# Edge counts kept in fp32 at the place of their logarithms, and turned there block by block

**Trace summary.** The page is one execution under the profiler, slowest core; times in us unless marked ns, Lnnn a source line. Parts: engine busy times, 40 slices in busy tenths (PEclk is TensorE's granted clock), DMA queues, the critical chain, the costliest instruction groups (busy, mean ns, idle before and its releaser), DMA issues.

```text
span 1221.4 us, 20820 instructions
## 1 busy us (share of the span) xinstructions
PE 1092.0 (89%) x7873; PEld 916.4 (75%) x7873; DVE 1016.5 (83%) x1739; ACT 651.5 (53%) x1080; POOL 160.4 (13%) x155
## 2 busy tenths in 40 slices
PE   4888649988988998799999989999979999999996
PEld 1544536666666666599999989999978888788885
DVE  7788789999999999887586499999987765277864
ACT  0544878998998999722301256766622322232431
POOL 3000000000000000010009021111510006231111
PEclk9899669999999999989999999999989999999998
DMA  3011120110202020453323711202132123335111
GB/s 137 14 52 62 47 84 29 57 59 27 85 1 85 1 90 1 133 192 113 102 87 135 253 56 43 78 1 96 44 138 87 40 65 127 113 116 210 62 66 48
DMA packets 39858, 98.94 MB, mean 81 GB/s; under 512 B 4467, under 2 KB 17147, under 8 KB 39765
## 3 DMA queue, kind: packets, MB, share of 16 engines
q1 hardware_dynamic: 39766, 97.66, 23.1%
HBM read 70.74 MB, written 26.90 MB: 80 GB/s over the span
## 4 chain that ended last, share of the span: by engine, by line
PE 46%; DVE 34%; issue 12%; ACT 4%; DVEq 1%; DMA 1%; POOL 1%; SPq 0%; POOLq 0%; ACTq 0%
PE psum L882 14%; PE psum L965 13%; DVE R L1491 12%; PE psum L993 9%; DVE R L1479 7%; DVE R L1621 5%; DVE R L1631 5%; PE psum L680 3%; DVE et_lo L1648 1%; PE psum L946 1%; PE psum L930 1%; PE psum L782 1%; ACT LC L1099 1%; PE psum L976 1%; DVE LC L1355 1%
## 5 line engine op out<-in xcount | busy, mean ns | idle before, releaser
L823 PE MATMUL psum<-ident,R 128*128 128x128 f32 (+3 forms) x1200 | 159.3, 281 | 50.2 <-ACT R L1114 49.8
L823 PEld LDWEIGHTS psum<-ident,R 128*128 128x128 f32 (+3 forms) x1200 | 129.2, 143 | 91.9 <-ACT R L1114 73.9
L1491 DVE CUSTOM_DVE_ANT_0 R<-R,LC 128x1250 f32<-128x1250 f32 x120 | 175.5, 1464 | 0.0
L1114 ACT ACTIVATE R<-R,row_max 128x1250 f32<-128x1250 f32 x120 | 161.4, 1345 | 4.9 <-DVE row_max L1491 3.6
L837 PE MATMUL psum<-R 128*64 128x256 f32 (+3 forms) x1200 | 149.2, 388 | 0.0
L1130 ACT COPY R<-psum 128x1280 f32<-128x1280 f32 x120 | 143.4, 1195 | 2.4 <-PE psum L823 2.1
L882 PE MATMUL psum<-w_hi,x1T_hi 128*128 128x256 f32 (+1 forms) x480 | 136.3, 284 | 2.2 <-issue 1.6
L882 PE MATMUL psum<-w_lo,x1T_hi 128*128 128x256 f32 (+1 forms) x480 | 135.3, 282 | 0.0
L882 PE MATMUL psum<-w_hi,x1T_lo 128*128 128x256 f32 (+1 forms) x480 | 135.1, 282 | 0.0
L1926 POOL TENSOR_TENSOR rstd<-rstd,minus_half 128x1 f32<-128x1 f32 (+1 forms) x40 | 32.0, 800 | 732.2 <-DVE rstd L1504 732.2
L1479 DVE SCALAR_TENSOR_TENSOR R<-R 128x1250 f32<-128x1250 f32 x80 | 122.1, 1527 | 0.9 <-DMA R<-rows_spill 0.9
(11 more groups left out here) (220 smaller groups left out, 2616.8 us busy)
## 6 DMA issues: line engine op xcount, KB each, us to landing
R<-rows_spill SPq DMA_DIRECT2D x20, 625.0 KB, 5.2
rowbuf<-rows_spill SPq DMA_DIRECT2D x14, 625.0 KB, 5.2
lc_spill<-LC SPq DMA_DIRECT2D x9, 625.0 KB
LC<-lc_spill SPq DMA_DIRECT2D x9, 625.0 KB, 5.8
res_spill<-colbuf SPq DMA_DIRECT2D x36, 128.0 KB, 2.9
R<-res_spill SPq DMA_DIRECT2D x9, 512.0 KB, 3.6
R<-in_x_dram SPq DMA_DIRECT2D x1, 3456.0 KB
res_spill<-R SPq DMA_DIRECT2D x9, 384.0 KB
```

The costliest lines, as they stand in the source:

```text
L823: last = e.transpose(turn0[r % 2][0:m, s, 0:n_dst], ring[0:n_dst, r % RING0, s * P:s * P + m], ident[0:n_dst, 0:n_dst])
L1114: e.activation(ring[0:m, r % RING0, :], ring[0:m, r % RING0, :], ACT.Exp, bias=row_max[0:m, r % RING:r % RING + 1], scale=-1.0, accum_out= ...
L1491: e.tensor_tensor_reduce(slot, slot, LC[0:m, i, :], 1.0, MIN_CEILING, ALU.add, ALU.min, row_max[0:m, r % RING:r % RING + 1]).then_inc(S.le ...
```

**Starting point.**

| what | value |
|---|---|
| median of 3 runs | 1224.68 us (1222.66 to 1225.66) |
| profiled execution, its own time | 1223.14 us |
| its span | 1221.4 us |
| busy over the span | PE 1092.0, DVE 1016.5, ACT 651.5, POOL 160.4 us |
| 17.0 to 60.0 us | DVE busy 33.7 of 43.0 us |
| 60.0 to 127.7 us | DVE busy 59.7 of 67.7 us |
| 127.7 to 163.4 us | PE 19.2, DVE 27.2, ACT 32.2 us busy of 35.7; granted clock 0.64 |
| idle of DVE ahead of leaky0 (L1479) for the DMA of rows | 0.9 us in all |
| 200.0 to 499.0 us | PE 266.2, DVE 299.0, ACT 278.9 us busy of 299.0; granted clock 0.99 |

**Computes.**

```python
src = concatenate([_s, _d, _loop]); dst = concatenate([_d, _s, _loop])   # sorted by dst
ft = einsum('nhd,od->nho', hv, W)
a1 = sum(ft * attn_l, -1); a2 = sum(ft * attn_r, -1)
e = leaky_relu(a1[src] + a2[dst], 0.2)
m = segment_max(e, dst);  w = exp(e - m[dst])
alpha = w / max(segment_sum(w, dst)[dst], 1e-16)
agg = segment_sum(alpha[:, :, None] * ft[src], dst)
out = relu(agg + einsum('nhd,od->nho', hv, W_res))
x = layernorm(x + out)        # then the second network, over the same edges
```

**Change tried.** CT becomes LC itself: counts are added up in fp32 at the place where their logarithms will stand, and the scratch of the count moves to R1. The memset that clears the counts goes from 6250 to 12500 fp32 words a partition. There is no widening. A tile k of rows and its mirror, the columns of k in the rows above it, are turned together (2k+1 blocks), from the last tile to the first, and Ln writes them back in place in two instructions. In the first pair of heads layer 0 takes the tiles from the last to the first; three masks and three negates stay ahead of the rows or between the logarithms, and the other seven masks (DVE) and negates (ACT) stand between rows 1 to 8. The rows of heads 1 and 2 are loaded as soon as the edges are counted.

```diff
-        CT = view(R1, 0, [NT, N], U16)
-        turned = [view(R1, NT * N // 2 + b * NT * P, [NT, P]) for b in range(2)]
-        assert NT * N // 2 + 2 * NT * P <= R1.shape[1]
+        CT = LC
         edge_at = [0]
 ...
         def edge_view(shape, dt=F32, parts=P):
-            ap = view(LC2, edge_at[0], shape, dt, parts)
+            ap = view(R1, edge_at[0], shape, dt, parts)
             n = 1
 ...
             edge_at[0] += n if dt in (F32, I32) else (n + 1) // 2
-            assert edge_at[0] <= NT * N
+            assert edge_at[0] <= RING * N
             return ap
 ...
+        def unit_tiles0(n):
+            return unit_tiles(U - 1 - n if n < U else n % U)
+
         def rows0(n):
-            g, u = divmod(n, U)
-            return [(h, i) for h in (2 * g, 2 * g + 1) for i in unit_tiles(u)]
+            g = n // U
+            return [(h, i) for h in (2 * g, 2 * g + 1) for i in unit_tiles0(n)]
+
+
+        def turn_place(s, down):
+            if s < 2:
+                first = (0, 3) if s == 0 else (0, 6)
+                return psum[:, first[down]:first[down] + (2 if first[down] == 6 else 3), :]
+            first = 4 * (s % 2) + 2 * down
+            return psum[:, first:first + 2, :]
+
+        def turn_sum(s, down):
+            return turn_place(s, down).rearrange("p a b -> p (a b)")
+
+        TURNS = 2 * NT - 1
 ...
             load_row0(0)
-            e.wait_ge(S.counts_turned, NT)
-            e.wait_ge(S.lc, NT)
+            e.wait_ge(S.counted, 1)
             load_row0(1)
 ...
             e.wait_ge(S.counted, 1)
-            for k in range(NT):
+            e.wait_ge(S.rowsT, 2 * NP)
+            for s in range(NT):
+                k = NT - 1 - s
                 m = rows[k]
-                b = k % 2
-                e.wait_ge(S.wide_dve, k + 1)
-                e.wait_ge(S.wide_act, k + 1)
-                if k >= 2:
-                    e.wait_ge(S.lc_ln, k - 1)
-                for i in range(NT):
-                    last = e.transpose(banks[4 * b + i // 4][0:m, (i % 4) * P:(i % 4) * P + rows[i]],
-                                       turned[b][0:rows[i], i, 0:m], ident[0:rows[i], 0:rows[i]])
+                if s in (1, 2):
+                    e.wait_ge(S.lc_ln, 2 * s - 1)
+                elif s > 2:
+                    e.wait_ge(S.lc_ln, 2 * (s - 2) + 1 if s > 3 else 2)
+                for j in range(k + 1):
+                    last = e.transpose(turn_sum(s, 0)[0:m, j * P:j * P + rows[j]], CT[0:rows[j], j, k * P:k * P + m],
+                                       ident[0:rows[j], 0:rows[j]])
                 last.then_inc(S.counts_turned, 1)
+                if s > 2 and k:
+                    e.wait_ge(S.lc_ln, 2 * (s - 2) + 2)
+                for j in range(k):
+                    last = e.transpose(turn_sum(s, 1)[:, j * P:j * P + m], CT[0:m, k, j * P:(j + 1) * P],
+                                       ident[0:m, 0:m])
+                if k:
+                    last.then_inc(S.counts_turned, 1)
 ...
             def use0(n, sources):
-                g, u = divmod(n, U)
-                w = sum(rows[i] for i in unit_tiles(u))
+                g = n // U
+                w = sum(rows[i] for i in unit_tiles0(n))
                 for s in sources:
 ...
                     e.wait_ge(S.agg_kept, n)
-                for j, (at, m) in enumerate(cols_of(unit_tiles(n % U))):
+                for j, (at, m) in enumerate(cols_of(unit_tiles0(n))):
                     last = e.transpose(banks[7][0:m, j * P:(j + 1) * P], aggT[:, b, at:at + m],
 ...
-            e.wait_ge(S.lc_ln, NT)
-            e.wait_ge(S.terms0, 2)
+            e.wait_ge(S.terms0, 3)
             shares = [range(0, 4), range(4, 7), range(7, NT)]
 ...
-            def widen(k):
-                m = rows[k]
-                if k >= 2:
-                    e.wait_ge(S.counts_turned, k - 1)
-                e.copy(turned[k % 2][:, HT:NT - 1, 0:m], CT[:, HT:NT - 1, k * P:k * P + m])
-                e.copy(turned[k % 2][0:last_rows, NT - 1:NT, 0:m],
-                       CT[0:last_rows, NT - 1:NT, k * P:k * P + m]).then_inc(S.wide_act, 1)
-
             def negate(k):
                 m = rows[k]
-                e.wait_ge(S.lc, k + 1)
+                e.wait_ge(S.lc, NT - k)
                 e.mul(LC[0:m, k, :], LC[0:m, k, :], -1.0).then_inc(S.lc_neg, 1)
-            e.wait_ge(S.counted, 1)
-            widen(0)
-            for k in range(NT):
+            neg_at = {2: NT - 1, 4: NT - 2, 7: NT - 3}
+            for s in range(NT):
+                k = NT - 1 - s
                 m = rows[k]
-                if k + 1 < NT:
-                    widen(k + 1)
-                if k >= 2:
-                    negate(k - 2)
-                e.wait_ge(S.counts_turned, k + 1)
-                e.activation(LC[0:m, k, :], psum[0:m, 4 * (k % 2):4 * (k % 2) + 3, :].rearrange(
-                    "p a b -> p (a b)")[:, 0:N], ACT.Ln, bias=tiny[0:m, :], scale=2.0).then_inc(S.lc_ln, 1)
-
-            for k in range(NT - 2, NT):
-                negate(k)
+                e.wait_ge(S.counts_turned, min(2 * s + 2, TURNS))
+                e.wait_ge(S.diag, s + 1)
+                e.activation(LC[0:m, k, 0:k * P + m], turn_sum(s, 0)[0:m, 0:k * P + m], ACT.Ln, bias=tiny[0:m, :],
+                             scale=2.0).then_inc(S.lc_ln, 1)
+                if k:
+                    e.activation(LC[:, 0:k, k * P:k * P + m], turn_sum(s, 1)[:, 0:k * P].rearrange(
+                        "p (j d) -> p j d", d=P)[:, :, 0:m], ACT.Ln, bias=tiny[:, :], scale=2.0).then_inc(S.lc_ln, 1)
+                if s in neg_at:
+                    negate(neg_at[s])
+
             e.activation(diag_ln[:, 0:NT - 1], diag_count[:, 0:NT - 1], ACT.Ln, bias=2.0, scale=2.0)
 ...
             def keep_agg0(n):
-                w = sum(rows[i] for i in unit_tiles(n % U))
+                w = sum(rows[i] for i in unit_tiles0(n))
                 e.wait_ge(S.used0, n + 1)
 ...
             def keep_turned0(n):
-                g, u = divmod(n, U)
+                g, u = n // U, unit_tiles0(n)[0] // 2
                 turned_ = banks[7][:, 0:XW].rearrange("p (t c) -> p t c", t=2)
 ...
-            e.wait_ge(S.res_out, 16 * NT)
+            neg_after = {2: NT - 4, 3: NT - 5, 4: NT - 6, 5: NT - 7, 6: NT - 8, 7: NT - 9, 8: NT - 10}
             for r in range(ROWS0):
 ...
                 exp0(r)
+                if r in neg_after:
+                    negate(neg_after[r])
+                if r == 8:
+                    e.wait_ge(S.res_out, 16 * NT)
                 if r:
 ...
-            def widen(k):
-                if k >= 2:
-                    e.wait_ge(S.counts_turned, k - 1)
-                e.tensor_copy(turned[k % 2][:, 0:HT, 0:rows[k]],
-                              CT[:, 0:HT, k * P:k * P + rows[k]]).then_inc(S.wide_dve, 1)
+            def count_loops(k):
+                m = rows[k]
+                if k < NT - 1:
+                    e.wait_ge(S.diag, NT - 1 - k)
+                e.tensor_tensor_reduce(colbuf[0:m, 0:m], CT[0:m, k, k * P:k * P + m], ident[0:m, 0:m], 1.0, 0.0,
+                                       ALU.mult, ALU.add, diag_count[0:m, k:k + 1]).then_inc(S.diag, 1)
 ...
                 m = rows[k]
-                e.wait_ge(S.lc_ln, k + 1)
+                e.wait_ge(S.lc_ln, 2 * (NT - 1 - k) + 1)
                 e.scalar_tensor_tensor(out=LC[0:m, k, :], in0=LC[0:m, k, :], scalar=NO_EDGE_FACTOR, in1=LC[0:m, k, :],
-                                       op0=ALU.mult, op1=ALU.min)
-                if k:
-                    e.wait_ge(S.lc, k)
-                e.tensor_tensor_reduce(colbuf[0:m, 0:m], CT[0:m, k, k * P:k * P + m], ident[0:m, 0:m], 1.0, 0.0,
-                                       ALU.mult, ALU.add, diag_count[0:m, k:k + 1]).then_inc(S.lc, 1)
+                                       op0=ALU.mult, op1=ALU.min).then_inc(S.lc, 1)
             e.wait_ge(S.counted, 1)
-            widen(0)
-            for k in range(NT):
-                if k + 1 < NT:
-                    widen(k + 1)
-                if k:
-                    mask(k - 1)
-            mask(NT - 1)
+            for k in reversed(range(NT)):
+                count_loops(k)
 ...
                 e.wait_ge(S.leaky0, r + 1)
+                if n < U:
+                    e.wait_ge(S.lc_neg, NT - i)
                 if r >= RING:
 ...
             e.wait_ge(S.ft, NT * KT)
-            e.wait_ge(S.lc, NT)
-            for b in range(2):
-                e.memset(turn0[b][96:P, NT - 1, :], 0.0).then_inc(S.terms0, 1)
             e.tensor_scalar(att_part0, att[:, :, :], 1.0 - SLOPE, None, ALU.mult).then_inc(S.terms0, 1)
-            e.wait_ge(S.terms0, 3)
+            mask(NT - 1)
+            mask(NT - 2)
+            e.wait_ge(S.terms0, 1)
             leaky0(0)
             leaky0(1)
-            e.wait_ge(S.diag_ln, 1)
-            e.tensor_scalar(diag_ln[:, 0:NT - 1], diag_ln[:, 0:NT - 1], -1.0, None, ALU.mult)
```

(24 more changed lines are left out.)

**Estimate beforehand.** The prediction took counting, the ring of rows and their logarithms to be paced by DVE. It summed +5.3 us less 2 to 3 to +2 to +3 on 1224.7, and predicted 1226.5 us, range 1219 to 1230.

**After the run.** About level: a run takes 0.3% less time than it did.

| what | before | after |
|---|---|---|
| median | 1224.89 us (1222.03 to 1228.10, 18 runs) | 1222.30 us (1217.75 to 1225.48, 18 runs) |
| ratio, after to before | | 0.997, 95% interval 0.9958 to 0.9983 |
| profiled execution, its own time and span | 1223.14, 1221.4 us | 1217.92, 1216.2 us |
| last count added to the counts (end) | 127.7 us | 132.5 us |
| first minimum (least0(0), start) | 163.4 us | 148.9 us |

The change made the kernel 0.3% faster: 3.7 us by the ratio, which compares all executions, and 2.6 us by the medians. In what follows a short execution of the changed kernel is one of at most 1219.4 us, and a long one is any other.

A forecast was written before the change was run, and what follows sets the result against it.

The forecast's parts named there:

- end of the count: Start of the kernel: POOL's doubled memset makes the whole count begin 5.3 us later, with nothing behind it to absorb that.
- from there to the first minimum: Logarithms after the count: least0(0) needs the second negate only and starts 13 to 15 us earlier on the old axis.
- from there to the last minimum: Rows of layer 0: seven masks (10.2 us), 0.5 small work, about 1.9 wait added; 0.9 us DMA idling gained.
- DVE's casts wait for POOL's clearing, and the count carries the delay to the end: Kernel start: DVE's edge-list casts seem held while POOL writes, so the count begins 5.3 us later, unabsorbed.
- The first logarithm can start some 4.4 us in, 19 blocks at 0.23 us: After the count: PE turns 19 blocks at 0.23 us each before the first Ln, some 4.4 us.
- Ln pairs of 2.4, 2.6, 2.3, 2.1 and 1.8 us: Logarithm stage: Ln times of tiles 9 to 5, which with two negates and waits precede the first minimum.
- Seven masks of 1.46 us, 0.5 us of small work, 1.9 us of wait go into the row stream: Rows: masks (10.2 us), small work and the wait for the last Ln's PSUM move into DVE's full row stream.
- The strongest way to the other side was that the casts are not held: Kernel start, rival: casts not held by POOL, or no longer than now, leaving only the gain, 1220.5 us; chance of faster 0.17.

The follow-up runs named there:

- long trace: Second trace of the changed kernel, from a rerun with nothing else changed; the traced execution took 1223.24 us.
- unchanged copy: The changed kernel run again with nothing else changed, on the same chip as the kernel with each block turned twice: 1221.00 us against 1226.00, ratio 0.9962.

**Why the prediction was wrong: it made the gain behind the count too small.**

The forecast was a gain of 2 to 3 us in the logarithms and rows, less than the 5.3 us that a longer clearing would cost, so 1226.5 us, a little slower. The kernel became faster: 1222.30 us, ratio 0.997 (0.9958 to 0.9983). The clearing cost what was forecast. The main cause is the stage between the last count and the first minimum. It took 35.7 us and now takes 16.4 us in a short execution and 20.0 us in a long one, and of that the rows behind it give back only 9.4 to 9.7 us. The net gain there was 9.9 us in the short trace and 6.0 us in the long one, not 2 to 3.

Two parts of it can be told apart. With all ten masks and negates put ahead of the rows again, the stage took 29.4 us instead of 35.7 and the rows behind it 1.1 us less than before: this part, about 7.4 us, comes with turning in place without widening, with the new order of tiles and with the early load of rows, which no run takes apart. Putting masks and negates between the rows brought the first minimum 13.1 us forward and the last one 2.6 us.

| term | forecast | short trace | long trace |
|---|---|---|---|
| end of the count | +5.3 | +4.8 | +5.6 |
| from there to the first minimum | -13 to -15 | -19.3 | -15.7 |
| from there to the last minimum | about +12 | +9.4 | +9.7 |
| sum of the terms | +2 to +4 | -5.1 | -0.4 |

(Each against the trace before: its count ends at 127.7 us, its first minimum starts at 163.4 and its last one ends at 499.7; 132.5, 148.9 and 494.6 in the short trace, 133.3, 153.3 and 499.3 in the long one. The forecast's last term is 10.2 for masks, 0.5 for small work, 1.9 for a wait, less 0.9 for a wait for the DMA of rows.)

The forecast's own terms add up to +2.0 to +4.0 us. It wrote +2 to +3, and its 1226.5 us is only 1.8 us above the 1224.7 it started from, so it stood below its own sum. The sum was too high by still more.

- *DVE's casts wait for POOL's clearing, and the count carries the delay to the end.* Right. The casts ended at 16.1 instead of 10.9 us, the count 4.8 us later. With the old kernel's words cleared twice, the time rose to 1228.08 us against 1225.44. With half of the changed kernel's zeros written by ScalarE it fell to 1215.52 against 1225.44, and the rows ended 5.1 us sooner. The Trainium skill (SBUF — State Buffer, "SBUF: two separate sides") has DVE and GpSimd share a pair of ports, which a GpSimd instruction, or a DVE instruction in a two-port mode, holds to its end, while DVE's own pair and ScalarE's ports wait for nobody. The traces agree: a 0.25 us operation of DVE took 2.80 us beside a clearing by POOL, while DVE's reductions (0.79 us) and its copies out of PSUM (0.32 us) kept their length beside the same clearing, and a write of 6250 zeros a partition by ScalarE lengthened nothing.
- *The first logarithm can start some 4.4 us in, 19 blocks at 0.23 us.* This step failed in short executions. It took the lower of TensorE's two levels from one row of the old stage, in which both levels stood (ten blocks in 1.26 us and in 2.32 us) and neither moved the logarithms. In the short trace the clock was granted in full (2.4 GHz) from 127 to 147 us, ten blocks took 1.27 us, and the first logarithm started 2.2 us after the last count. In a long trace of the same kernel the clock was half (1.2 GHz) from about 133 to past 142 us, ten blocks took 2.32 us, the first logarithm started 3.9 us after the last count, and the stage took 3.6 us more. With each block turned twice the kernel took 1227.82 us, 6.8 more than its unchanged copy on the same chip, so PE's price for a block stands on the path. With PE's gap ahead of the stage filled with unused transposes, and a few more within it, six of six executions took 1217.03 to 1219.36 us, where 6 of 28 of the changed kernel took 1219.4 or less. The Trainium skill (TensorE: Matmul & The Clock Gate, "What's actually happening") remarks that the number of slow matmuls at a kernel's start differs between runs of one kernel. The two traces show such a difference in mid-kernel.
- The clock alone does not explain the miss. The longest of the 28 executions took 1225.48 us, so none reached the 1226.5 us of the forecast, and the long trace, at the level that the forecast assumed, still gained 6.0 us behind the count. That its stage took 20.0 us where the forecast's items add up to 20.1 is luck: the waits for PE ahead of the second and third tile took 4.0 us, not 2, and the logarithms were priced too long. From those 20.1 us the forecast went on with 13 to 15 us of saving, where 35.7 less 20.1 is 15.6. The two steps below failed in both traces.
- *Ln pairs of 2.4, 2.6, 2.3, 2.1 and 1.8 us.* Too long. They took 2.2, 2.2, 1.9, 1.7 and 1.5 us, 9.5 instead of 11.2: their durations add up to 10.4, and an instruction's first tenth of a microsecond lies under the one before it. That is 1.7 us of the miss, at either clock.
- *Seven masks of 1.46 us, 0.5 us of small work, 1.9 us of wait go into the row stream.* The mechanism was right, the size too large by 2.0 to 2.3 us. Masks and what follows them start every 1.37 us, which makes 9.6 us of 10.2. DVE waited 0.84 us for the last Ln in the short trace. And a wait of 0.5 us for PE that stands among the rows of the trace before is gone.
- *The strongest way to the other side was that the casts are not held.* They are. The kernel became faster by a larger saving behind them, and not by the way that the forecast had named.

What remains open is what decides, in an execution, whether the clock falls as the stage starts. In both traces PE stood idle for 1.80 us ahead of the first block, and it fell in one only. The times between the two traces, 1217.92 and 1223.24 us, are not all explained either: they do not fall into two groups, and only two executions of the unchanged program have a trace. Nor is it shown which of the two sets of unused transposes, those ahead of the stage or those within, keeps the clock up. The kernel before spreads over 6.1 us too, and no run shows why.

**What to carry to other kernels.**

Before pricing a short PE stage that engines wait for, look which of the two clock levels each stretch was granted, and give the sum at both: here the level moved the stage by 3.6 us, about as much as the change gained. A level that costs nothing in the kernel before, because another engine is the slower one, can cost time once that engine's work is gone. Work of POOL that writes SBUF while DVE prepares its first data can cost up to its own length: 5.2 us more of clearing in one instruction moved the start of the count by 5.2 us, while a second instruction of 6.3 us moved it by 2.5. Here ScalarE did nothing but load a table in the first 29 us, and it wrote half of the zeros free of charge. Interleaving preparation with the consumer's stream is worth less than it brings the stream's start forward, since the moved work is paid for inside: 13.1 us at the first minimum were 2.6 us at the last.

**What the hardware showed that was not expected.**

- DVE slipped in between two clearings by POOL: with two of 6250 words the casts ended at 9.5 us, with one of the same size (and its small successor) at 10.9 us. The second clearing took 6.31 us where the first took 5.31; DVE's next cast ran at its usual 0.80 us beside it.
- The sum of window counts (128x480, PSUM added to SBUF) took 655 ns whether its SBUF operand was uint16 or fp32.
- 22 unused transposes on PE made the kernel faster by some 3 us, 1218.82 against 1222.30 us (ratios to the kernel before 0.9945 and 0.997).
